# Setup loads on two queues, and a first graph layer projected for 42 nodes by one stationary operand

## What was changed

The loads are split. SyncE issues three edge loads and eight others at once, ahead of its wait for the memsets, under semaphores of their own; ScalarE's queue issues the other 26. GpSimd makes its iotas ahead of the memsets. VectorE's setup waits for the edge loads alone, then computes the scores of the first layer and a mask, and does the id arithmetic after them. `wc[0]` now lies in 126 rows, each of its three rows repeated 42 times, and ScalarE makes from it 42 blocks of 126 rows by 136 columns, of which block j keeps the three rows of node j. The input of 42 nodes is one stationary operand of 126 rows, loaded by six DMAs in two choices of 42 nodes (0 to 41, 8 to 49), and one matmul with two neighbouring blocks, 272 columns, gives a pair of nodes. The blocks and the input both lie in `accB`; for the second pass ScalarE makes the blocks again in the softmax step of the third layer, and the input is loaded from the end of the third layer's normalisations on.

```diff
+    CH = P // 3
+    CROW = 3 * CH
+    CAT = (0, J - CH)
...
-        x0T = accB[0:3].rearrange("p (b j) c -> p b j c", b=2)
+        N0 = 2 * COUT[0] + 2 * H
+        accB_f = accB[0:CROW].rearrange("p j c -> p (j c)")
+        block0 = accB_f[:, 0:CH * N0].rearrange("p (j n) -> p j n", n=N0)
+        x0C = accB_f[:, CH * N0:CH * N0 + 4 * P].rearrange("p (b k c) -> p b k c", b=2, k=2)
+        mask = sb("mask", [CROW, CH])
...
+        def loads_first():
+
+            n = COUT[0]
+            out = []
+            for c in range(3):
+                rows = slice(CH * c, CH * c + CH)
+                out += [(wc[0][rows, 0:n], T["W"][0][c:c + 1].to_broadcast([CH, n])),
+                        (wc[0][rows, n:2 * n], T["R"][0][c:c + 1].to_broadcast([CH, n]))]
+            return out + [(avec[:, 0, 0, 0:n], T["as"][0].unsqueeze(0).to_broadcast([P, n])),
+                          (avec[:, 0, 1, 0:n], T["ad"][0].unsqueeze(0).to_broadcast([P, n]))]
...
+        def loads_rest():
...
+                for dst, at in ((ei_row[:], T["edges"].unsqueeze(0).to_broadcast([P, 2, NE])),
+                                (ei_col[:, 0, :], T["edgesT"][0:E1, :]), (ei_col[0:E2, 1, :], T["edgesT"][E1:NE, :])):
+                    sp.dma_start(dst, at).then_inc(edges_loaded, 16)
+                for dst, at in loads_first():
+                    sp.dma_start(dst, at).then_inc(first_loaded, 16)
                 sp.wait_ge(cleared, 3)
...
-                for dst, s in loads:
-                    sp.dma_start(dst, s).then_inc(loaded, 16)
                 for pb in range(PB):
                     if pb:
-                        sp.wait_ge(nrm_ready, pb * (3 * NG))
-                    sp.dma_start(x0T, T["xT"][:, bass.ds(pb * 2, 2)]).then_inc(x_loaded, 16)
+                        sp.wait_ge(nrm_ready, (pb * 3 - 1) * NG)
+                    for k in range(2):
+                        for c in range(3):
+                            sp.dma_start(x0C[CH * c:CH * c + CH, :, k, :],
+                                         T["xT"][c, pb * 2:pb * 2 + 2, CAT[k]:CAT[k] + CH, :].rearrange("b j p -> j b p")
+                                         ).then_inc(x_loaded, 16)
                     sp.wait_ge(added, pb * (3 * NE) + (2 * NE + RING))
...
-                pool.memset(ids[:], 4 * VOCAB).then_inc(cleared, 1)
-                pool.memset(x_tok[:], 0.0).then_inc(cleared, 1)
-                pool.memset(after[:], 0.0).then_inc(cleared, 1)
                 pool.iota(iota_i[:], [[1, NE]], base=0, channel_multiplier=0).then_inc(iota_ready, 1)
                 pool.iota(iota_pi[:, 0:1], [[0, 1]], base=0, channel_multiplier=1).then_inc(iota_ready, 1)
                 pool.iota(iota_pi[:, 1:2], [[0, 1]], base=-J, channel_multiplier=1).then_inc(iota_ready, 1)
                 pool.memset(ones[:], 1.0).then_inc(iota_ready, 1)
+                pool.memset(ids[:], 4 * VOCAB).then_inc(cleared, 1)
+                pool.memset(x_tok[:], 0.0).then_inc(cleared, 1)
+                pool.memset(after[:], 0.0).then_inc(cleared, 1)
                 pool.wait_ge(cleared, 3)
...
-                act.wait_ge(loaded, (NLOAD - 1) * 16)
+                rest = loads_rest()
+                assert len(rest) == N_REST, len(rest)
+                for dst, at in rest:
+                    act.dma_start(dst, at).then_inc(loaded, 16)
+                act.wait_ge(wc0_ready, 1)
+
+                def blocks():
+
+                    for j in range(CH):
+                        act.activation(block0[:, j, :], wc[0][:], ACT.Copy, scale=mask[:, j:j + 1]).then_inc(block_ready, 1)
+
+                blocks()
+                act.wait_ge(loaded, N_REST * 16)
...
+                        if l == 2 and pb + 1 < PB:
+                            act.wait_ge(nrm_ready, (pb * 3 + 2) * NG)
+                            blocks()
...
-                            pe.wait_ge(x_loaded, pb * 16 + 16)
+                            pe.wait_ge(x_loaded, (pb + 1) * 6 * 16)
+                            pe.wait_ge(block_ready, (pb + 1) * CH)
...
+                                k = 0 if 2 * g < CH else 1
+                                at = 2 * g - CAT[k]
+                                pe.matmul(banks(l, G).rearrange("p a n -> p (a n)"), x0C[:, bb, k, :],
+                                          block0[:, at:at + 2, :].rearrange("p a n -> p (a n)"),
+                                          start=True, stop=True).then_inc(proj_ready, 1)
+                                return
                             for a in range(2):
-                                if l == 0:
-                                    lhs, w = x0T[:, bb, 2 * g + a, :], wc[0][:]
-                                elif l == 1:
+                                if l == 1:
...
-                v.wait_ge(ids_loaded, 5 * 16)
-                v.tensor_scalar(ids[:, 1, :], ids[:, 1, :], float(VOCAB), None, ALU.add).then_inc(ids_ready, 1)
-                v.tensor_scalar(ids[:, 2, :], ids[:, 2, :], float(2 * VOCAB), None, ALU.add).then_inc(ids_ready, 1)
-                v.wait_ge(loaded, (NLOAD - 1) * 16)
+                def scores(l, k):
+
+                    n = COUT[l]
+                    for s in range(2):
+                        chain(v.tensor_tensor(awork[0:k, 0:n], wc[l][:, 0:n], avec[0:k, l, s, 0:n], ALU.mult))
+                        chain(v.tensor_reduce(wc[l][:, 2 * n + s * H:2 * n + (s + 1) * H],
+                                              awork[0:k, 0:n].rearrange("p (h c) -> p h c", h=H), AX.X, ALU.add))
+
+                v.wait_ge(edges_loaded, 3 * 16)
...
+                v.wait_ge(first_loaded, N_FIRST * 16)
+                scores(0, CROW)
+                chain(v.tensor_tensor(mask[:], ident[0:CROW, 0:CH], ident[0:CROW, CH:2 * CH], ALU.add))
+                chain(v.tensor_tensor(mask[:], mask[:], ident[0:CROW, 2 * CH:3 * CH], ALU.add))
+                v.sem_inc(wc0_ready, 1)
+                v.wait_ge(ids_loaded, 5 * 16)
+                v.tensor_scalar(ids[:, 1, :], ids[:, 1, :], float(VOCAB), None, ALU.add).then_inc(ids_ready, 1)
+                v.tensor_scalar(ids[:, 2, :], ids[:, 2, :], float(2 * VOCAB), None, ALU.add).then_inc(ids_ready, 1)
                 v.wait_ge(set_pe, 1)
...
+                v.wait_ge(loaded, N_REST * 16)
+                for l in (1, 2):
+                    scores(l, P)
```

More of the change, by code:

```diff
@@ L45, in embed_stage @@
     LOW = -3.0e38
+    CH = P // 3
+    CROW = 3 * CH
+    CAT = (0, J - CH)
+    assert CH % 2 == 0 and CAT[1] % 2 == 0 and CAT[1] <= CH
     assert J % 2 == 0 and NE % 2 == 0 and NPK < 2 * KEEP and P < NE <= KEY and 2 * J <= P
@@ L102, in embed_stage @@
         isend = sb("isend", [P, NE])
-        wc = [sb(f"wc{l}", [(3, P, P)[l], 2 * COUT[l] + 2 * H]) for l in range(3)]
+        wc = [sb(f"wc{l}", [(CROW, P, P)[l], 2 * COUT[l] + 2 * H]) for l in range(3)]
         wc1 = sb("wc1z", [P, 2, 2 * COUT[1] + 2 * H])
@@ L152, in embed_stage @@
         loaded, cleared = sem("loaded"), sem("cleared")
+        edges_loaded, first_loaded = sem("edges_loaded"), sem("first_loaded")
+        wc0_ready, block_ready = sem("wc0_ready"), sem("block_ready")
         ids_loaded, ids_ready, rows_loaded = sem("ids_loaded"), sem("ids_ready"), sem("rows_loaded")
@@ L201, in in_turn @@
                         step(i - lag)
-        NLOAD = 34
+        N_FIRST, N_REST = 8, 26
+        def loads_first():
[8 more added lines that the diff above has]
+        def loads_rest():
+            out = []
+            for l in range(3):
+                n = COUT[l]
+                if l:
+                    for k in range(2 if l == 1 else 1):
+                        at = slice(64 * k, 64 * k + CIN[l])
+                        out += [(wc[l][at, 0:n], T["W"][l]), (wc[l][at, n:2 * n], T["R"][l])]
+                    out += [(avec[:, l, 0, 0:n], T["as"][l].unsqueeze(0).to_broadcast([P, n])),
+                            (avec[:, l, 1, 0:n], T["ad"][l].unsqueeze(0).to_broadcast([P, n]))]
+                out += [(bgb[:, l, 0:n], T["bg"][l].unsqueeze(0).to_broadcast([P, n]))]
+            for l in range(3):
+                n = COUT[l]
+                for k in range(P // n):
+                    out += [(gcol[n * k:n * k + n, l:l + 1], T["g"][l].unsqueeze(1)),
+                            (bcol[n * k:n * k + n, l:l + 1], T["b"][l].unsqueeze(1))]
+            return out + [(fpb[:], T["fpb"].unsqueeze(0)), (fng[:], T["fng"].unsqueeze(0).to_broadcast([P, DM])),
+                          (fnb[:], T["fnb"].unsqueeze(0).to_broadcast([P, DM]))]
         with nc.Block() as block:
@@ L381, in project @@
                                 pe.wait_ge(acc_ready, (pb * 3 + l) * NG + G - ring(l) + 1)
+                            if l == 0:
+                                k = 0 if 2 * g < CH else 1
[4 more added lines that the diff above has]
+                                return
                             for a in range(2):
-                                if l == 0:
```

(3 more changed lines are left out.)

## The computation

```python
def _gat(x, src, dst, W, a_s, a_d, bias):
    h = (x @ W).reshape(G, Jn, H, C)
    es = jnp.einsum('gjhc,hc->gjh', h, a_s)[:, src]
    ed = jnp.einsum('gjhc,hc->gjh', h, a_d)[:, dst]
    e = jax.nn.leaky_relu(es + ed, 0.2)
    ...            # softmax over the edges that end in one node
    out = jnp.zeros((G, Jn, H, C), e.dtype).at[:, dst].add(alpha[..., None] * h[:, src])
    return out.reshape(G, Jn, H * C) + bias

for W, a_s, a_d, bg, R, g, b in layers:
    h = _gat(x, src, dst, W, a_s, a_d, bg)
    res = x @ R
    x = jax.nn.gelu(_layer_norm(h + res, g, b), approximate=False)
x = x.reshape(Bb * Tt, J * DIMS[-1]) @ fpW + fpb
```

## The kernel as it stood

| what | us |
|---|---|
| time, median of three | 6320.32 |
| profiled execution, its own time | 6291.15 |
| its span | 6289.4 |
| busy in the span: PE / DVE / ACT / POOL | 3906.9 / 5690.2 / 3244.1 / 4763.9 |
| first-layer matmul records at 3x136, both passes | 400, of 0.429 each (median) |
| DVE for a pair in the first layer: residual, scores (means) | 0.292, 0.165 |
| first edge of the first edge loop | starts at 120.95 |

### Its profile

How to read it: one execution, slowest core, us unless ns; L and a number is a source line. 1 busy time by engine, 2 the same in 40 slices (tenths; PEclk the granted TensorE clock), 3 DMA queues, 4 the chain that set the end, 5 groups by cost and what they waited for, 6 DMA issues and landing times. The chain is left out here.

```text
span 6289.4 us, 59390 instructions
## 1 busy us (share of the span) xinstructions
PE 3906.9 (62%) x13720; PEld 2243.3 (36%) x13720; DVE 5690.2 (90%) x7312; ACT 3244.1 (52%) x5534; POOL 4763.9 (76%) x3337
## 2 busy tenths in 40 slices
PE   3412333156767767677676776766767766576777
PEld 3212322133333334333343333433333333255556
DVE  5788678859999999999999999999999999887778
ACT  1312132245666666666666656656666665544445
POOL 5263333359999999999999999999999999733334
PEclk8756576579999999999999999999999999988778
DMA  1000000034444444444444444444444444300000
GB/s 27 1 11 1 2 1 11 11 124 159 164 166 159 173 159 165 165 161 171 160 166 163 160 165 166 166 165 158 165 166 161 168 160 171 115 3 2 2 2 2
DMA packets 171481, 694.93 MB, mean 110 GB/s; under 512 B 27969, under 2 KB 34626, under 8 KB 171138
## 3 DMA queue, kind: packets, MB, share of 16 engines
q1 hardware_dynamic: 169608, 688.25, 30.0%
q0 software_dynamic: 1536, 3.14, 0.2%
HBM read 684.77 MB, written 6.55 MB: 110 GB/s over the span
## 5 line engine op out<-in xcount | busy, mean ns | idle before, releaser
L1032 PE MATMUL m_PS<-m_pr,ident 128*128 128x512 f32 (+1 forms) x6144 | 2497.5, 544 | 906.4 <-DVE m_pr L1156 906.1
L816 POOL TENSOR_TENSOR m_hs<-m_u,m_BC 128x1280 f32<-128x1280 f32 x1024 | 2991.2, 2921 | 62.1 <-DVE m_u L1173 62.1
L1148 DVE TENSOR_TENSOR_SCAN m_hs<-m_PS,m_hs 128x640 f32<-128x640 f32 x2048 | 2937.6, 1469 | 5.8 <-POOL m_hs L816 3.8
L873 ACT ACTIVATE m_PS<-m_dt,m_A 128x640 f32<-128x640 f32 x2048 | 1613.4, 794 | 912.2 <-DVE m_hs L1148 898.6
L1032 PEld LDWEIGHTS m_PS<-m_pr,ident 128*128 128x128 f32 x6144 | 1135.0, 195 | 2168.6 <-DVE m_pr L1156 1133.2
L823 POOL TENSOR_TENSOR m_pr<-m_hs,m_BC 128x384 f32<-128x384 f32 x1024 | 1085.5, 1060 | 184.3 <-DVE m_hs L1148 179.1
L1156 DVE TENSOR_TENSOR m_pr<-m_hs,m_PS 128x896 f32<-128x896 f32 x1024 | 1082.5, 1057 | 8.4 <-DVE m_hs L1148 7.0
L276 POOL TENSOR_TENSOR g_prod<-g_hbuf,g_E 128x128 f32<-128x128 f32 (+1 forms) x888 | 471.3, 568 | 633.8 <-ACT g_E L328 606.7
L862 ACT COPY m_PS<-m_BC 128x448 f32<-128x448 f32 x1024 | 546.4, 534 | 155.9 <-DVE m_pr L1156 107.6
L1357 POOL TENSOR_SCALAR f_negm<-f_top 128x1 f32<-128x1 f32 x160 | 33.5, 209 | 444.7 <-DVE f_top L1557 260.5
L362 PE MATMUL g_TB<-ident,g_nrm 128*128 128x128 f32 x200 | 64.1, 322 | 443.8 <-DVE g_nrm L498 439.1
(11 more groups left out here) (241 smaller groups left out, 4330.0 us busy)
## 6 DMA issues: line engine op xcount, KB each, us to landing
m_BC<-m_scr SPq DMA_DIRECT2D x1024, 640.0 KB, 3.7
m_scr<-m_CB SPq DMA_DIRECT2D x32, 160.0 KB, 4.2
m_hs<-in_cwr SPq DMA_DIRECT2D x4, 512.0 KB, 3.9
out<-f_res SPq DMA_DIRECT2D x20, 64.0 KB, 1.5
m_inw<-in_in_w SPq DMA_DIRECT2D x4, 256.0 KB, 3.8
m_dtw<-in_dw SPq DMA_DIRECT2D x4, 256.0 KB, 3.5
m_xw<-in_xw SPq DMA_DIRECT2D x8, 64.0 KB, 3.6
m_outw<-in_ow SPq DMA_DIRECT2D x4, 128.0 KB, 3.3
```

Source lines behind the costliest of these rows:

```text
L816: pool.tensor_tensor(hs[:, g % RH], u[:, p % 2], BC[:, g % UB:g % UB + 1, 0:S].to_broadcast([P, DT, S]), ALU.mult).then_inc(w_ready, 1)
L873: act.activation(half[d], dt_[:, p % 2, d], ACT.Exp, scale=A[:, l, d, n:n + 1]).then_inc(da_ready, 1)
L1032: ins = pe.matmul(Y[:, a:e], ident[:], pr[:, g % RP, a:e], start=False, stop=False, skip_group_check=True)
L1148: v.tensor_tensor_scan(hs[:, g % RH, d, :], half[d], hs[:, g % RH, d, :], 0.0, ALU.mult, ALU.add).then_inc(scan_done, 1)
```

## On the chip

Faster: a run takes 0.67% less time than it did.

The change makes the kernel faster: 6278.43 us (median of four, 6276.81 to 6281.77) against 6321.24 us, ratio 0.9933 (95% interval 0.9915 to 0.995). That is 43 us, where 70 were forecast, and the time lies 2.4 us above the upper end of the range, 6276 us.

A forecast was written before the change was run, and what follows sets the result against it. PE's first-layer projection was taken as the bound, the gain hanging on its clock: 20 (start) + 20 and 22.5 (passes) + 4.5 (wait) + 3 (attention) = 70 us, giving 6251 us, range 6238 to 6276; if the clock stays at 0.50, 6295 us.

The forecast's parts named there:

- VectorE starts at 30.72 us, TensorE at 48.36, 20 us gained: Setup before first pass: needing only the edge loads, vector ends near 23 us, PE starts near 28; 20 us gained.
- two terms of 20 and one of about 1.5: First pass: 20 us from the earlier start, 20 from the faster pass, and its part of the attention matmuls' 3 us.
- The gathers barely miss the path: First edge loop: GpSimd's gathers end near 75 to 77 us, the loop starts near 79; they may return a few microseconds.
- The fused matmul streams the same columns, and gains only by the clock: First layer's projection, both passes: with 126 rows the clock rises from 0.50, 23 us a pass; gains 20 and 22.5 us.
- The second pass loses its wait of 4.35 us and has no gap for the clock to fall in: Second pass: the 4.35 us wait for x goes, the clock has no gap, the 42 copies hide in an edge loop.
- 22.5 + 4.5: Second pass: 22.5 us from the projection at the higher clock, 4.5 us in the sum beside the 4.35 us wait.
- Faster attention matmuls after each pass give 3 us more: Attention matmuls after each pass of the first layer: faster, 3 us more.
- A block costs 0.25 us, and TensorE starts near 28 us: Scalar in the setup: issues until 16 to 17 us, table load 1.3, 42 masked copies at 0.25 us, 10.5 us.

## Review

### Why the prediction was wrong

**The main cause of the measured gain** is the fused projection, which runs at TensorE's higher clock: a pass takes 22 to 26 us instead of 46. It alone takes the kernel to 6279.82 us, against 6278.43 us for the whole change; the two-queue setup alone gives 6314.09 us, 7 us under 6321. **The main cause of the shortfall** is GpSimd's 48 gathers, which slow the other engines in the first pass. Without them in either kernel the same change is worth 59 us.

**"VectorE starts at 30.72 us, TensorE at 48.36, 20 us gained": wrong, and the step that failed.** The sum counted the earlier start in full and let the first pass run freely behind it. It took its start from the profiled execution, 6291.15 us, 28 us below the fastest of the three timed ones. In a second trace of the kernel before, of an execution of 6318.17 us, TensorE starts at 76.4 us, because VectorE's chained setup instructions follow at 1.40 us instead of 0.25 while GpSimd's 48 gathers run, and the changed kernel, whose TensorE does start at 31.5 us, pays by stalling from 39 to 84 us. In both the first pass gets going when the gathers are over: the last is issued at 74.0 us in the one and, since the ids now arrive later, at 79.6 us in the other, so that they end near 81 us, where 75 to 77 were forecast. The first edge moved from 149.0 to 127.1 us, 22 us, where two terms of 20 and one of about 1.5 had been forecast for it. With the gathers taken out of both kernels it moves from 122.5 to 84.6 us, 38 us, and the whole change is worth 59 us. So some 16 of the 27 missing microseconds are the gathers' doing.

**"The gathers barely miss the path": wrong, and the other half of that failure.** They were weighed only as work that GpSimd must finish ahead of its first edge. They do their harm earlier, to the handovers of the other engines. Taking them out of the changed kernel gives 47 us (6231.26), spreading the same 48 in three parts 39 us (6239.59).

**"The fused matmul streams the same columns, and gains only by the clock": right.** With 3 rows filled, TensorE was busy for 45.48 of 46 us at a granted 0.50, which is 1.2 GHz; with 126 rows it is busy for 22.00 of 22 us at 1.00, 2.4 GHz. The change also made the matmuls wider, 272 columns instead of 136. The third layer of the kernel before tells the two apart: its matmuls have 136 columns as well, but fill 128 rows, and a window of its projection, in which transposes of 128 columns take turns with them, shows 1.00 at 13.06 us busy of 16 (PE, PEld, DVE, ACT, POOL busy, granted clock, DMA, GB/s):

```profile
450.00:466.00 16.00, 13.06 (x88) 10.06 (x86) 12.77 (x60) 10.44 (x29) 0.00 (x0) 1.00 0.01 2
```

In the first pass of the changed kernel without gathers 100 records took 26.12 us, where 25.5 were forecast. The Trainium skill ("TensorE: Matmul & The Clock Gate", section "What's actually happening") says that the clock follows how busy TensorE has been. In this case's rows matmuls of 3 rows, back to back for 45 us, stayed at 0.50 all the same.

**"The second pass loses its wait of 4.35 us and has no gap for the clock to fall in": right.** From the last edge of the first pass to the first edge of the second took 123.8 us before and 96.2 after, 27.6 us less, where 22.5 + 4.5 were forecast. The 42 blocks of the second pass, 12.64 us at 528.96, lie in an edge loop and cost nothing that the trace shows.

**"Faster attention matmuls after each pass give 3 us more": wrong.** The transposes right behind the second pass's projection do take 1.08 us instead of 1.95. But from the last copy of h to the first edge the first pass takes 26.9 us before and after, and the second 24.8 and 24.7.

**"A block costs 0.25 us, and TensorE starts near 28 us": too low.** The blocks step at 0.30 us in the changed kernel, 12.65 us for 42 instead of 10.5, and begin at 18.75 us, about a microsecond late. So TensorE starts at 31.5 us: without the gathers its start moves by 18.3 us (49.9 to 31.6), not 20.

**Not forecast: the rest of the program is some 9 us longer in the changed kernel's trace, and the change isn't shown to be the reason.** From the first edge of the second pass to the end takes 5576.4 us in the second trace of before and 5585.9 us after. Some 8 of the 9 lie between the first matmul of the Mamba stage and the first result of the attention stage, 4298.9 us against 4307.0. But the same stretch from the second pass's first edge takes 5583.1 us with the setup change alone, which keeps the old projection, and 5574.2 us, the shortest of all, with the whole change and the gathers in three parts. The granted clock in the opening of the Mamba stage doesn't settle it either. Windows of the same work in the second trace of before, in the changed kernel, and in the changed kernel without gathers:

```profile
1325.00:1335.00 10.00, 7.16 (x43) 5.70 (x42) 0.00 (x0) 2.35 (x6) 0.00 (x0) 1.00 0.00 0
```
```profile
1276.00:1286.00 10.00, 8.06 (x26) 6.62 (x26) 0.00 (x0) 1.57 (x4) 0.00 (x0) 0.50 0.00 0
```
```profile
1233.00:1243.00 10.00, 7.58 (x46) 6.37 (x47) 0.00 (x0) 1.97 (x5) 0.00 (x0) 1.00 0.00 0
```

The third has 1.00 here, and its stretch to the end is the longest, 5587.4 us. The cause stays open. Of the 11 us that are missing without the gathers too, the late start is about 2 and the attention term about 3; the other 6 or so fall in this open part.

**Two reasons for the stall that fell.** One was that ScalarE had run through the instructions it holds: with the setup change alone, no blocks and far fewer instructions, it stalls even sooner. The other was the 26 loads on ScalarE's queue: with the projection alone there are none, and VectorE's setup and the last 19 blocks step at 1.40 us for the most part all the same. **What stays open** is what in the gathers slows a semaphore's way. Their data are few: 48 GB/s in the stall. The Trainium skill ("DMA: Bandwidth & Descriptors", section "Why a DMA increments its semaphore by 16 and not by 1") says that for transfers which GpSimd generates all 16 DMA engines add one each. By that page the 48 gathers would make 768 updates, an estimate. The first trace of the kernel before agrees: from 52 to 76 us it holds 48 recorded changes from DMAs in each 4 us, in which about three gathers are issued. No run here changed the number of updates alone, and that the gathers' completions crowd the others' is an idea, not shown.

### What to carry to other kernels

Before building a forecast on a trace, hold its execution's own time against the timed ones: 28 us apart, in a forecast of 70, meant that the starting point was not the usual one. An early start is worth little while something else slows the handovers: here the new setup alone gave 7 us, and the same 48 gathers of GpSimd in three parts of 21 us, instead of one run of 63, gave 39 us, in recorded executions. And where a matmul fills few of the array's rows, packing more of the contraction into one stationary operand can pay through the clock even when the number of columns streamed stays the same.

### What the runs showed of the hardware that was not expected

- While GpSimd's gathers ran, one every 1.30 us, instructions chained by a semaphore on one engine mostly followed at 1.40 us instead of 0.25, and a pair of nodes, passed through three engines, took 4.2 to 5.6 us instead of 0.46; with the setup change alone up to 10.5. Why one is twice the other is open.
- It set in 16 to 26 us after the first gather in the four traces with one long run of gathers that have it, and ended within 7 us of the last one's start. VectorE and ScalarE need not slow at the same time: with the projection alone VectorE's chain slowed from 35 us, ScalarE's blocks from 49. One execution of the kernel before, of the same program, went through the same gathers without it.
- The traces also hold fewer recorded semaphore changes then: in each 4 us between 48 and 72 us 61 to 63 in the first trace of the kernel before, 5 to 8 in the second. Whether the changes or only their records are held up, and whether an unrecorded execution would stall as well, these runs can't tell, since all of them were recorded.
- The Trainium skill ("NOTIFIC — the notification-queue block", section "7.1 Overflow: three behaviours, one of which stalls the engine") says that a full queue of such records can be set to stall what writes to it. No run here shows whether it does.
